# One value product at every step in place of two at every odd step

## The diff under test

At every step from the third on, the value product of the step two back is made. The products of steps 10 and 11 of a unit come at steps 0 and 1 of the next, as one each. Before, steps e-3 and e-2 were done together at each odd step e. The order of the products among themselves, their operands and the buffers stay.

```diff
 LAG = 2
-PV_EVERY = 2
...
-                    if e % PV_EVERY == PV_EVERY - 1:
-                        for back in range(LAG + PV_EVERY - 1, LAG - 1, -1):
-                            if e >= back:
-                                pv_step(n, g, e - back)
-                            elif not first:
-                                pv_step(n - 1, (g - 1) % GROUPS, NSTEP + e - back)
+                    if e >= LAG:
+                        pv_step(n, g, e - LAG)
+                    elif not first:
+                        pv_step(n - 1, (g - 1) % GROUPS, NSTEP + e - LAG)
```

## The program it belongs to

```python
x = x + attn(_layernorm(x))
x = x + ffn(_layernorm(x))
# attn
q, k, v = heads(x @ Wq.T), heads(x @ Wk.T), heads(x @ Wv.T)
q, k = _layernorm(q, gq, bq), _layernorm(k, gk, bk)
scores = jnp.where(causal, jnp.einsum('nhld,nhmd->nhlm', q, k), NEG)
out = jnp.einsum('nhlm,nhmd->nhld', softmax(scores), v)
return out @ Wo.T + bo
```

## Baseline

| | |
|---|---|
| time, median of 3 runs (range) | 1047.15 us (1045.49 to 1047.84) |
| profiled execution, its time | 1050.01 us |
| profiled execution, its span | 1048.3 us |
| TensorE matmul busy | 923.0 us (88%) |
| TensorE weight load busy | 640.1 us (61%) |
| VectorE busy | 683.9 us (65%) |
| ScalarE busy | 564.0 us (54%) |
| GpSimd busy | 354.6 us (34%) |
| value products, first and last start | 105.9 us, 681.1 us |

### Its profile

The page is one execution under the profiler, slowest core; times in us unless marked ns, Lnnn a source line. Parts: engine busy times, 40 slices in busy tenths (PEclk is TensorE's granted clock), DMA queues, the critical chain, the costliest instruction groups (busy, mean ns, idle before and its releaser), DMA issues. The chain is left out here.

```text
span 1048.3 us, 21589 instructions
## 1 busy us (share of the span) xinstructions
PE 923.0 (88%) x7072; PEld 640.1 (61%) x7072; DVE 683.9 (65%) x1412; ACT 564.0 (54%) x1208; POOL 354.6 (34%) x413
## 2 busy tenths in 40 slices
PE   1485989997989997899999999869999999999996
PEld 1363545554555554555555543458888888888885
DVE  7364887785887776888765777363656555664642
ACT  2202666674676665577665665735454444444443
POOL 5002342343234334234333421232343324334232
PEclk9755899999999998999996988969999999999999
DMA  1316415334414542532453350041011010110000
GB/s 70 77 45 147 107 33 123 97 77 117 118 34 96 123 93 74 123 87 52 108 123 87 77 123 2 2 145 42 1 61 61 0 60 0 60 60 0 21 21 21
DMA packets 37203, 72.48 MB, mean 69 GB/s; under 512 B 5488, under 2 KB 6896, under 8 KB 36848
## 3 DMA queue, kind: packets, MB, share of 16 engines
q1 hardware_dynamic: 37104, 71.21, 26.6%
HBM read 37.64 MB, written 29.36 MB: 64 GB/s over the span
## 5 line engine op out<-in xcount | busy, mean ns | idle before, releaser
L920 DVE TENSOR_REDUCE maxima<-ring 128x1 f32<-128x512 f32 (+3 forms) x640 | 369.5, 631 | 138.7 <-PE ring L444 79.3
L665 ACT ACTIVATE prob<-ring 128x512 f32<-128x512 f32 (+2 forms) x640 | 306.4, 564 | 141.1 <-PE ring L474 140.6
L434 PE MATMUL ring<-k_t,q_t 48*128 48x512 f32 (+3 forms) x768 | 150.4, 415 | 58.5 <-DMA k_t<-spill_dram 29.9
L801 POOL TENSOR_SCALAR_AFFINE_SELECT prob<-prob 128x512 f32<-128x512 f32 x128 | 82.1, 642 | 319.6 <-ACT prob L665 319.6
L474 PE MATMUL ring<-q_t,k_t 64*128 64x512 f32 (+3 forms) x768 | 153.2, 425 | 18.3 <-issue 10.9
L1439 POOL TENSOR_TENSOR h<-h 128x512 f32<-128x512 f32 x64 | 83.3, 1302 | 214.8 <-ACT h L1361 214.8
L492 PE MATMUL u_ps<-prob,v_one 128*32 128x512 f32 (+3 forms) x1536 | 152.1, 515 | 1.0 <-ACT u_sb L650 0.5
L434 PEld LDWEIGHTS ring<-k_t,q_t 48*128 48x128 f32 x768 | 75.5, 201 | 108.7 <-ACT prob L665 54.2
L1565 DVE TENSOR_TENSOR h_lo<-h,h_hi 128x512 fp32r<-128x512 f32 x64 | 54.5, 852 | 125.3 <-ACT h_hi L1368 125.3
L474 PEld LDWEIGHTS ring<-q_t,k_t 64*128 64x128 f32 x768 | 70.5, 193 | 77.5 <-issue 39.9
L1357 ACT ACTIVATE h<-h_ps,bias_in 128x512 f32<-128x512 f32 x64 | 44.1, 688 | 107.2 <-PE h_ps L1255 107.2
(11 more groups left out here) (178 smaller groups left out, 1727.6 us busy)
## 6 DMA issues: line engine op xcount, KB each, us to landing
spill_dram<-turned_hi SPq DMA_DIRECT2D x64, 256.0 KB, 3.5
q_t<-spill_dram SPq DMA_DIRECT2D x64, 192.0 KB, 3.8
k_t<-spill_dram SPq DMA_DIRECT2D x64, 192.0 KB, 4.4
spill_dram<-turned_lo SPq DMA_DIRECT2D x64, 128.0 KB, 3.3
y_dram<-y_sb SPq DMA_DIRECT2D x16, 256.0 KB, 2.1
a_in<-attn SPq DMA_DIRECT2D x7, 512.0 KB, 3.2
f_x_in<-x_dram SPq DMA_DIRECT2D x7, 512.0 KB, 3.9
x_work<-x_dram SPq DMA_DIRECT2D x3, 1024.0 KB, 4.9
```

The lines of the kernel that those rows point to most:

```text
L434: last = nc.tensor.matmul(to[parity][:, i * w:(i + 1) * w], q_t[rows, g % 2, slab, qt * P:(qt + 1) * P], k_t[rows, g % 2, slab, k0:k0 + w] ...
L665: nc.scalar.activation(prob[:, e % P_RING, parity, s0:s1, 0:w], bank(where, "scores", 2 * pair + parity)[:, 0:(s1 - s0) * w].rearrange("p ...
L801: nc.gpsimd.affine_select(out=tile, in_=tile, compare_op=ALU.is_ge, fill=0.0, base=0, pattern=[[0, HG], [1, P]], channel_multiplier=-1).th ...
L920: nc.vector.tensor_reduce(maxima[qb][:, slot - KPB * qb, h0:h0 + 2 * many - 1:2], bank(where, "max", 2 * m + parity)[:, 0:many * w].rearra ...
```

## Expected

The prediction took TensorE to set the pace in the attention part. From 1047 us it added 13 us for more groups and took off 4 us for waits: 1056 us, range 1042 to 1068 us.

## On the chip

Slower: a run takes 2.9% more time than it did.

| kernel | median us (range) | ratio to before, 95% interval |
|---|---|---|
| before | 1046.32 (1043.07 to 1047.84) | |
| after | 1075.51 (1074.79 to 1081.52) | 1.0289, 1.0251 to 1.0326 |

A forecast was written before the change was run, and what follows sets the result against it.

The forecast's parts named there:

- More groups of value products: TensorE's value products in attention: twelve groups a unit in place of six, 96 more at 0.14 us, adding 13 us.
- The waits: TensorE's waits in attention, for exponentials and the products' bank: changes in both directions, together giving back 4 us.
- The thinner work behind odd steps: Filler behind odd steps shrinks to one product, so bursts there meet fuller banks; no size of its own.
- The bank that the products fill: At a new query block, the copy freeing the products' bank has less time; that wait was 0.5 us in all.

## Looking back

### Why the prediction came out too small

The forecast was 1056 us, slower by about 9 us; it is 1075.5 us, slower by 29 us. The direction held, the size did not.

- **More groups of value products.** The forecast counted 96 more groups, each 0.14 us for entering and leaving, 13 us in all. This term held in size. TensorE is 12.9 us longer busy in the attention part; in steps without a new wait two more groups cost 0.28 us; with four of the six pairs split, 64 more groups, the kernel took 1055.75 us against 1048.31 us, 0.12 us a group. The Trainium skill, "TensorEngine Tiling (Array Packing)", Key Properties, says that a change of tiling mode drains TensorE; the 0.12 to 0.14 us for each more group fit that, though no run shows the draining by itself.
- **The waits.** The forecast let them give back 4 us. This is the step that failed: TensorE's idle time grew by 13.1 us. The forecast took TensorE's own list as what sets the pace, asked how much work stands behind each burst of scores, and which waits for exponentials it could hide. It put at nothing what a moved product delays on the other engines.
- **The main cause** is that the new single products at steps 0 and 4 of a unit (one of the 16 stretches of twelve steps that make up the attention part) stand in front of work from which another engine then runs without a pause for two steps or more, and TensorE meets that engine again. With only these two pairs of products split and the other four kept, the kernel took 1071.57 us against 1048.31 us, ratio 1.0214 (1.0170 to 1.0258): a third of the new groups brings 23 of the 29 us. With the four other pairs split instead the ratio is 1.0095 (1.0057 to 1.0133).
- **The product at step 4** stands in front of the transposes of q and k. ScalarE waits for those and then needs all its time up to step 6, where TensorE waits for it. So in these steps ScalarE's chain sets the pace, and 0.57 us more in front of the transposes is 0.5 us more for the unit, which the shorter step 5 does not return. This is shown by a pair of runs: with this one product alone and in front of the transposes, all other pairs kept, the kernel took 1062.54 us, ratio 1.0161 (1.0116 to 1.0206); with the same product behind the transposes 1045.70 us, ratio 1.0000 (0.9973 to 1.0027). About 8 of these 17 us are the 0.5 us a unit; the rest goes with a lower granted clock (0.925 to 0.930 over the program, 0.935 to 0.946 with the product behind), and why the clock falls more there stays open.
- **The product at step 0** stands in front of the scores of step 1. In the trace with single products at steps 0 and 4 they start 3.91 us after those of step 0, where with the one at step 4 alone it is 3.33 us; VectorE begins to reduce them 0.57 us later, has no pause up to step 4, and TensorE waits 0.72 us for it there, where it was 0.21 us. A unit at a granted clock of 1.00 takes 35.91 us in place of 35.22 us. For the whole kernel the ratios 1.0214 and 1.0161 differ by about 5 us, but their intervals overlap. The projection round of step 0, which the product also delays, is not needed for this: with all even steps' products behind the other work of their steps the scores of step 1 still start 3.99 us in, TensorE still waits 0.85 us at step 4, and only 9 us came back (1064.16 us against 1073.41 us, both with the PSUM banks of before). That the delay goes through VectorE's list is read from these traces; no run took it apart.
- **The thinner work behind odd steps.** The forecast expected fuller banks there, and this came: at step 0 of the sixth unit TensorE waits 1.93 us for the exponentials where step 11 in front of it has one product (the change, and the run with the pairs of steps 1 and 5 kept), and 1.07 or 1.08 us where it has two (before, and the run with only the pairs of steps 1 and 5 split). With the pairs of steps 1 and 5 kept, step 0 there took 5.22 us in place of 4.37 us, at a granted clock of 1.00. In the change it took 7.32 us, since its own product is in it and the clock is low after the wait; it is the same in the second and the tenth unit. The mean granted clock over the attention part is 0.95 before and after all the same.
- **The bank that the products fill.** The forecast feared that its copy-out comes too late; that wait went from 0.5 us to 1.6 us in all, and is no main cause.
- **Other banks.** With the banks of before and the products as in the change the kernel took 1073.41 us, so the new rotation of banks is no cause either.

The lengths of the seventh unit, from its first scores to those of the next, show the parts without the clock, which was granted at 1.00 in all of them:

| single products | us | more than before |
|---|---|---|
| none (before) | 34.65 | |
| at step 4, behind the transposes | 34.72 | 0.07 |
| at step 4, in front of the transposes | 35.22 | 0.57 |
| at steps 0 and 4 | 35.91 | 1.26 |
| at steps 2, 6, 8 and 10 | 35.27 | 0.62 |
| at every step, even steps' behind their other work | 35.81 | 1.16 |
| at every step (the change) | 36.30 | 1.65 |

Steps 0 and 4 with 1.26 us and the other four with 0.62 us make 1.88 us, and the change has 1.65 us, so the parts are not quite independent.

### What to carry to other kernels

Before a piece of work is moved in an engine's list, look at what it is put in front of: if another engine starts a long chain from that, the chain's delay is paid even where the moved work itself is saved later. Here a wait on that engine two steps further down was the sign that its chain set the pace. The same piece can be free where its engine would wait anyway: one product cost 17 us in front of the transposes and nothing behind them. Putting the work behind one such chain does not help if it then stands in front of the next: the product at step 0 delayed the scores of step 1 on either side of the projection round.

### What the runs showed of the hardware

A wait of about 2 us can cost more than itself through TensorE's clock, and need not. At step 0 of the sixth unit, after:

```profile
298.25 0.55 PE L433 MATMUL ring<-k_t,q_t 48*128 48x256 f32 x4 [1.93 <-ACT prob L662]
...
300.43 0.41 PE L404 MATMUL ring<-w_lo,xt_hi 128*128 128x192 f32 x1
300.65 0.41 PE L404 MATMUL ring<-w_hi,xt_lo 128*128 128x192 f32 x1
```

and the same work before:

```profile
287.64 0.50 PE L434 MATMUL ring<-k_t,q_t 48*128 48x256 f32 x4 [1.07 <-ACT prob L665]
...
288.47 0.28 PE L405 MATMUL ring<-w_lo,xt_hi 128*128 128x192 f32 x1
288.58 0.27 PE L405 MATMUL ring<-w_hi,xt_lo 128*128 128x192 f32 x1
```

The stretch behind the wait, after (its bounds and length in us, the busy time of PE, PEld, DVE, ACT and POOL with their instructions, the granted clock, DMA share, GB/s):

```profile
298.20:302.50 4.30, 4.25 (x29) 3.00 (x29) 2.74 (x7) 1.73 (x4) 0.64 (x1) 0.60 0.31 56
```

After the wait of 1.93 us the matmuls of the projection round start 0.22 us apart, and 0.60 is the mean granted clock, a mix of the two levels, 1.2 and 2.4 GHz; after the wait of 1.07 us they start 0.11 us apart. The Trainium skill, "TensorE: Matmul & The Clock Gate", What's actually happening, says that the clock has just these two states; the rows agree, with 0.22 against 0.11 us between the same matmuls.

The step took 7.32 us in place of 4.37 us. But the same wait does not always bring the clock down. With the products as in the change and the banks of before, the same step had the same wait of 1.93 us in the second and in the sixth unit:

```profile
139.09 0.51 PE L434 MATMUL ring<-k_t,q_t 48*128 48x256 f32 x4 [1.93 <-ACT prob L672]
...
298.20 0.60 PE L434 MATMUL ring<-k_t,q_t 48*128 48x256 f32 x4 [1.93 <-ACT prob L672]
```

In the second unit the granted clock was 1.00 over the next 4.3 us and the step took 5.79 us; in the sixth it was 0.60 and the step took 7.32 us, so the low clock cost 1.53 us here. And in the fourth unit of the run with one product ahead of the transposes the mean granted clock was 0.72 over 12 us, and the last waits before it fell were only 0.22 and 0.48 us, where the same waits in the seventh unit left it at 1.00. So a short wait's cost can't be read from its length.
